# Reordering the expert stage and the outer norm of a decoder kernel on one core

### Which function is being tuned?

```
x = x + _L0_xattn_ref(_layernorm(x), ctx, ...)   # 16 heads; only the top 32 of 77 scores of a row are kept
x = x + _L0_ffn_ref(_layernorm(x), ...)          # 8 routed experts (best 2 by the router) and 2 shared ones
x = x + _L1_attn_ref(_layernorm(x), ...)         # windows of 128 with the window before, causal; then

# inside L1_attn, for z = _layernorm(x):
x1 = ln1(z + attention(z))                       # "inner norm"
out = ln2(x1 + relu(x1 @ ff1 + b1) @ ff2 + b2)   # "outer norm"

# one expert of L0_ffn
silu(xf @ w1) * (xf @ w3) @ w2
```

### What was edited?

In the expert stage the last down product of `older` moves ahead of the keys, values and queries of `soon`, and the copy of its result ahead of ScalarE's first relu (`drop_scalar`). The second set of kept scores of `now` moves from chunk 9 to chunk 10, and its exponentials to the end of the round. The expert norm's first half moves from VectorE to GpSimd, except for the last two batches, and GpSimd adds the experts' result to x before this. In the block stage the outer norm of batch p-3 moves, in rounds that have a `soon`, from before the value copy to the place that it has in the other rounds, behind the z of a later batch and before the sum.

```diff
--- before.py
+++ after.py
@@ -1590,13 +1590,12 @@
         if last:
             after(pe, s, last, "oT")
             token_out_tensor(k, s, s.oT, w_of(k, s.stage, "wo", KC), HI + 3).then_inc(*s.sig.up("x_out_ps"))
+        if older:
+            expert_down_tensor(k, pe, s, older, PAIRS_E - 1)
         if soon:
             context_kv_tensor(k, pe, s, soon, HI + 1)
             after(pe, s, soon, "zT")
             query_tensor(k, s, soon, s.zT, HI)
-        if older:
-            expert_down_tensor(k, pe, s, older, PAIRS_E - 1)
-        if soon:
             after(pe, s, soon, "k")
             after(pe, s, soon, "v_sb")
             after(pe, s, soon, "q")
@@ -1625,8 +1624,6 @@
                 all_scores_tensor(k, pe, s, soon, 1)
             if now and j == 4:
                 turn_tops_tensor(k, pe, s, now, HI, 3 * P)
-            if now and j == 9:
-                kept_scores_tensor(k, pe, s, now, 1)
             if last and j >= 3:
                 expert_turn_tensor(k, pe, s, last, j - 3)
             if last and j >= 5 and j % 2:
@@ -1635,6 +1632,8 @@
                 if soon:
                     after(pe, s, soon, "left", 2)
                 kept_scores_tensor(k, pe, s, now, 0)
+            if now and j == 10:
+                kept_scores_tensor(k, pe, s, now, 1)
 
 
 def expert_hidden_scalar(k, act, s, u, j):
@@ -1688,17 +1687,16 @@
             a(flat(s.oT), k.ps[:, HI + 2, :], ACT.Copy).then_inc(*s.sig.up("x_oT"))
         if older:
             expert_aT_scalar(k, act, s, older, PAIRS_E - 1)
+            experts(act, s, older, "out_ps")
+            if older.n:
+                act.wait_ge(*s.sig.at("done", 0, older.n - 1, 1))
+            a(flat(s.f.out), k.ps[:, 3, :], ACT.Copy).then_inc(*s.sig.up("f_out"))
         if now:
             drop_scalar(k, act, s, now, 0)
         if soon:
             context_kv_scalar(k, act, s, soon, HI + 1, True)
             context_kv_scalar(k, act, s, soon, HI + 1, False)
             query_scalar(k, act, s, soon, HI)
-        if older:
-            experts(act, s, older, "out_ps")
-            if older.n:
-                act.wait_ge(*s.sig.at("done", 0, older.n - 1, 1))
-            a(flat(s.f.out), k.ps[:, 3, :], ACT.Copy).then_inc(*s.sig.up("f_out"))
         if n == B:
             turned_z_scalar(k, act, one, first, HI)
         if last:
@@ -1721,10 +1719,12 @@
                 drop_scalar(k, act, s, now, 1)
                 if soon:
                     left_scalar(k, act, s, soon, 1)
-            if now and j in (7, 9):
-                turned_probs_scalar(k, act, s, now, j // 9)
             if last and j >= 3 and j % 2:
                 expert_aT_scalar(k, act, s, last, (j - 3) // 2)
+            if now and j == 7:
+                turned_probs_scalar(k, act, s, now, 0)
+        if now:
+            turned_probs_scalar(k, act, s, now, 1)
 
 
 def expert_norm_vector(k, dve, s, u, i):
@@ -1803,6 +1803,9 @@
         v.scalar_tensor_tensor(f.gate, f.kept, 0.5, over(f.rec), ALU.mult, ALU.mult).then_inc(*s.sig.up("f_gate"))
 
 
+SHARED_Z = (B - 2, B - 1)
+
+
 def expert_half_z_vector(k, dve, s, u):
     experts(dve, s, u, "norm", 13)
     k.nc.vector.tensor_scalar(s.f.z[:, 0, :], k.xs[:, SPARE + 2 * u.n, :], s.f.mv[:, 0, 0:1], s.f.rstd[:, 0:1],
@@ -1847,7 +1850,8 @@
     if last and at == DONE_AT:
         for i in range(13):
             expert_norm_vector(k, dve, s, last, i)
-        expert_half_z_vector(k, dve, s, last)
+        if last.n in SHARED_Z:
+            expert_half_z_vector(k, dve, s, last)
     if last and at in GATES_AT:
         expert_gates_vector(k, dve, s, last, GATES_AT.index(at))
 
@@ -1923,8 +1927,9 @@
 def expert_z_gpsimd(k, pool, s, u):
     experts(pool, s, u, "norm", 13)
     hold(k, pool, "gpsimd")
-    k.nc.gpsimd.tensor_scalar(s.f.z[:, 1, :], k.xs[:, SPARE + 2 * u.n + 1, :], s.f.mv[:, 1, 0:1], s.f.rstd[:, 1:2],
-                              ALU.subtract, ALU.mult).then_inc(*s.sig.up("f_z"))
+    for t in ((1,) if u.n in SHARED_Z else (0, 1)):
+        k.nc.gpsimd.tensor_scalar(s.f.z[:, t, :], k.xs[:, SPARE + 2 * u.n + t, :], s.f.mv[:, t, 0:1],
+                                  s.f.rstd[:, t:t + 1], ALU.subtract, ALU.mult).then_inc(*s.sig.up("f_z"))
 
 
 def expert_a_gpsimd(k, pool, s, u, j):
@@ -1944,12 +1949,12 @@
     pool.wait_ge(*s.norms.sig.at("n_step", 0, 0, 2 + RSQRT_STEPS))
     for n in range(B + 2):
         now, last, older, soon, later = neighbours(s.steps, n)
-        if last:
-            expert_z_gpsimd(k, pool, s, last)
         if older:
             x = x_at(k, older.n)
             experts(pool, s, older, "out")
             k.nc.gpsimd.tensor_tensor(x, x, s.f.out, ALU.add).then_inc(*s.sig.up("done"))
+        if last:
+            expert_z_gpsimd(k, pool, s, last)
         if n and soon:
             context_v_gpsimd(k, pool, s, soon)
             attended_bias_gpsimd(k, pool, s, soon)
@@ -2153,8 +2158,6 @@
             own_k_vector(k, dve, s, soon, 3)
         if last:
             mean_vector(k, dve, s, last)
-        if soon and p >= 3:
-            outer_norm_vector(k, dve, s, s.steps[p - 3])
         if soon:
             own_v_vector(k, dve, s, soon, 3)
         if last:
@@ -2171,7 +2174,7 @@
             constants_vector(k, one)
             dve.wait_ge(*k.loaded["L1_xattn"])
             own_v_vector(k, dve, one, own, HI + 3)
-        if p >= 3 and not soon:
+        if p >= 3:
             outer_norm_vector(k, dve, s, s.steps[p - 3])
         if p == B - 1:
             norms_part_vector(k, dve, one.norms, 0)
```

### What did one profiled run look like?

The page is one execution under the profiler, slowest core; times in us unless marked ns, Lnnn a source line. Parts: engine busy times, 40 slices in busy tenths (PEclk is TensorE's granted clock), DMA queues, the critical chain, the costliest instruction groups (busy, mean ns, idle before and its releaser), DMA issues.

```text
span 3210.6 us, 52264 instructions
## 1 busy us (share of the span) xinstructions
PE 2960.6 (92%) x20671; PEld 1965.0 (61%) x20671; DVE 1883.3 (59%) x6450; ACT 1238.5 (39%) x1935; POOL 446.1 (14%) x464
## 2 busy tenths in 40 slices
PE   7999999988988989978988899997999999998998
PEld 4666667865555546655555556565677667766653
DVE  5534333699999447765778768573333444434455
ACT  2222212336565433323333568553223333323443
POOL 0010000124343300000010346310000000000000
PEclk9999999989999999999999779899999999998999
DMA  3000000010000100000000010100000000000000
GB/s 127 1 1 1 1 0 1 1 52 2 2 1 1 34 32 1 2 5 2 1 1 10 19 35 24 44 2 27 1 0 1 1 1 1 1 1 4 6 1 27
DMA packets 22029, 37.76 MB, mean 12 GB/s; under 512 B 2132, under 2 KB 19733, under 8 KB 20760
## 3 DMA queue, kind: packets, MB, share of 16 engines
q1 hardware_dynamic: 20968, 34.02, 3.1%
q10 hardware_dynamic: 816, 0.39, 0.1%
HBM read 26.81 MB, written 2.10 MB: 9 GB/s over the span
## 4 chain that ended last, share of the span: by engine, by line
PE 77%; DVE 17%; ACT 4%; issue 2%; DMA 0%; DVEq 0%; SPq 0%; POOL 0%; ACTq 0%; POOLq 0%
PE ps L414 45%; DVE arena L567 4%; PE ps L619 2%; PE ps L3015 2%; PE ps L2323 2%; PE ps L515 2%; PE ps L3034 2%; PE ps L2277 2%; PE ps L685 2%; ACT arena L673 2%; PE ps L1557 2%; PE ps L726 2%; DVE arena L1891 2%; PE ps L552 1%; PE ps L2888 1%
## 5 line engine op out<-in xcount | busy, mean ns | idle before, releaser
L414 PE MATMUL ps<-weights,arena 128*128 128x256 f32 (+4 forms) x2480 | 696.6, 430 | 47.4 <-DVE arena L1772 21.9
L414 PEld LDWEIGHTS ps<-weights,arena 128*128 128x128 f32 (+1 forms) x2480 | 463.6, 197 | 211.4 <-issue 91.1
L414 PE MATMUL ps<-arena,weights 128*128 128x256 f32 (+4 forms) x1726 | 564.0, 475 | 14.6 <-DMA weights<-in_w_L_attn 5.9
L414 PEld LDWEIGHTS ps<-arena,weights 128*128 128x128 f32 (+1 forms) x1726 | 319.3, 193 | 220.1 <-issue 155.7
L414 PE MATMUL ps<-arena 128*128 128x256 f32 (+4 forms) x1618 | 428.3, 418 | 6.0 <-ACT arena L4549 1.5
L414 PEld LDWEIGHTS ps<-arena 128*128 128x128 f32 (+2 forms) x1618 | 299.4, 189 | 116.0 <-issue 75.1
L567 DVE TENSOR_REDUCE arena<-ps 128x16 f32<-128x1232 f32 (+2 forms) x96 | 179.1, 1865 | 145.9 <-PE ps L545 46.4
L673 ACT ACTIVATE arena<-ps 77x2048 f32<-77x2048 f32 (+1 forms) x112 | 210.1, 1876 | 128.4 <-PE ps L619 67.5
L1891 DVE MATCH_REPLACE8 arena<-arena 128x77 f32<-128x77 f32 x1024 | 214.4, 225 | 0.0
L2290 ACT ACTIVATE arena<-ps 128x1536 f32<-128x1536 f32 x128 | 185.7, 1452 | 72.1 <-PE ps L2279 65.6
L854 POOL TENSOR_TENSOR x<-x,weights 128x512 f32<-128x512 f32 x32 | 43.9, 1372 | 1213.9 <-DVE arena L820 1165.4
(11 more groups left out here) (410 smaller groups left out, 4458.1 us busy)
## 6 DMA issues: line engine op xcount, KB each, us to landing
arena<-arena SPq DMA_DIRECT2D x156, 32.0 KB
weights<-in_w_L_ffn SPq DMA_DIRECT2D x1, 3848.0 KB, 11.6
weights<-in_w_L_attn SPq DMA_DIRECT2D x1, 3840.0 KB, 15.0
weights<-in_w_L_xattn SPq DMA_DIRECT2D x3, 1024.0 KB, 6.3
weights<-in_w_L_ffn SPq DMA_DIRECT2D x1, 3072.0 KB, 9.8
x<-in_x SPq DMA_DIRECT2D x2, 1024.0 KB
weights<-in_w_L_xattn SPq DMA_DIRECT2D x1, 2048.0 KB, 7.3
out<-x SPq DMA_DIRECT2D x8, 256.0 KB, 2.2
```

The source lines that it names most:

```text
L414: ins = k.nc.tensor.matmul(out, lhsT, rhs, start=start and i == 0, stop=i == n - 1)
```

### What were the times without the change?

| | |
|---|---|
| time, median of three | 3212.31 us (3206.9 to 3212.62) |
| the profiled execution | 3212.31 us, span 3210.6 us |
| busy share of the span | PE 92%, PEld 61%, DVE 59%, ACT 39%, POOL 14% |
| chain that ended last, by engine | PE 77%, DVE 17%, ACT 4% |
| granted TensorE clock, mean | 0.961 |
| expert stage, 809 to 863 us | PE busy 48.62, DVE 51.21, ACT 32.27, POOL 22.22 us of 54; granted clock 0.97 |
| ACT L673 (exponentials) | x112, mean 1876 ns |

### What was expected?

VectorE's order of work, almost without a gap, was taken to decide the block stage. 3212 us plus 16 for the block stage and 0 to 1 for the expert stage gave 3229 us, range 3217 to 3242.

### Faster or slower?

The kernel now needs 1.0% more time.

The changed kernel takes 3246.03 us (median of four, 3242.64 to 3250.09) where the kernel before takes 3212.25: 33.8 us more, ratio 1.0105 with a 95% interval of 1.0092 to 1.0118. The forecast was 3229 us, slower by 17, with a range of 3217 to 3242: the direction held, the size did not, and the measured time lies above the range. The profiled execution has a span of 3239.2 us, 28.6 over the 3210.6 of before, and a mean granted clock of 0.956 (0.961 before).

What follows compares the result with a forecast made beforehand.

Steps and rivals of the forecast that it cites:

- The block stage's step: Block stage, p = 3 to 6: VectorE's wait for the values goes unfilled, norm follows the copy; +4.0 us a batch, +16 us.
- TensorE's lower clock behind the longer waits: Block stage: TensorE's longer wait may cost it clock as well; no size given.
- Expert stage near zero: Expert stage: gains and losses together move it by -0.2 to +0.5 us a batch, near 0 in sum.
- half of z off VectorE: Expert stage, VectorE's chain: six batches of eight give VectorE 0.41 us back.
- clock kept at the logits: Expert stage: TensorE's shorter wait for the logits may keep its clock for the matmuls behind; up to 0.7 us a batch.
- exponentials exposed before the second output product: Expert stage: later second kept scores stand right before outputs needing their exponentials, exposing about 0.9 us.
- the clock term: Expert stage, TensorE at the logits: a shorter wait may keep the clock, up to 0.7 us a batch.

### Why the prediction had the direction and half the size

The forecast was 3229 us, in a range of 3217 to 3242; measured were 3246.03, from 3212.25 before. The block stage's step, 16 us for a wait that is no longer filled, was right. Two steps failed: TensorE's lower clock behind the longer waits was named and put at nothing in the sum (5.0 us in the block stage), and the expert stage was put near 0 where it cost 7.5 us, most of it by a collision between VectorE and GpSimd and by a wait for exponentials.

**The main cause.** In the block stage VectorE has to wait for TensorE's values before it can copy them. Before the change 5.9 us of outer norm ran in that wait; after it the wait stands empty (4.70 us) and the norm is done behind it, ahead of the score reductions that the round turns on. The round grows by the empty wait less the 0.72 us that VectorE idled before the first reduction: 4.70 - 0.72 = 3.98 us, as measured. With the block stage's change alone the kernel took 3233.32 us and not 3210.77, 22.6 of the 33.8 us measured for the whole change. That it is the empty wait, and not the later sum, was shown from two sides: with the norm even behind the sum TensorE no longer waited for the sum, and the kernel was as slow (3234.43 us); with the values computed 2.06 us earlier, the undisturbed round fell from 33.58 to 31.5 us.

**Block stage, size in VectorE's program: right.** The prediction reckoned 4.0 us a round, from the time at which the values are ready and VectorE's work behind it (its own terms give 3.9). The round at full clock grew by 3.98 us; four such rounds make 16. The wait of 4.69 us was read from a round that had no outer norm, and is 4.69 to 4.70 us in each of the four rounds now.

**Block stage, clock: named, but not priced.** The prediction said that TensorE's longer wait may cost clock and put nothing for it into the sum. In three of the four rounds the granted clock fell to 0.90 to 0.95, and they took 1.1 to 2.5 us more than the round at full clock, 5.0 us in the profiled execution. After waits of 2.85 and 1.49 us with 0.63 us of transposes between them, eight matmuls took 2.09 us and not 1.14, and the next reduction waits for those. The Trainium skill, "TensorE: Matmul & The Clock Gate", Part 1, says that an idle TensorE goes back to half its clock, which is also its default; by that rule a wait in such a round is paid a second time in the matmuls behind it, and the trace agrees. In the expert stage of the kernel before, eight matmuls behind a 4.10 us wait took 5.41 us at a granted clock of 0.68, so the price was on show.

**Expert stage near zero: wrong.** The prediction summed the expert stage's gains and losses to -0.2 to +0.5 us a round; an undisturbed round grew by 1.08 us, and with the expert changes alone the kernel took 3218.25 us, 7.5 over before. The terms of an undisturbed round (they add up to 1.12 us):

| term, us a round | predicted | measured |
|---|---|---|
| half of z off VectorE | -0.41 | -0.41 |
| from the gates to the end of the third chunk (predicted: clock kept at the logits) | up to -0.7 | -0.44 |
| exponentials exposed before the second output product | +0.9 | +1.05 |
| VectorE held up by GpSimd's addition | not seen | +0.92 |

The term that was missing decides the sign. The change makes the experts' result ready earlier and has GpSimd add it to x before its z. That puts the addition beside VectorE's Newton steps, and a step of 0.16 us takes 1.09, since it ends with GpSimd's 1.09 us addition. It lies on the chain: norm, selection, gates, third expert chunk. With the addition behind the z again the step was 0.16 us in every round and the kernel 7.3 us faster. The Trainium skill, "SBUF — State Buffer", section "Who interferes with whom", says that a VectorE instruction with two SBUF inputs contends with a GpSimd instruction that reads SBUF, and that the one that comes second waits until the other has ended. The trace agrees: SCALAR_TENSOR_TENSOR reads y twice and starts 0.03 us behind the addition, while the MAX8 and MATCH_REPLACE8 that run beside the addition when it is moved back, each with one tensor to read, keep their pace (2.33 us for 16 MAX8).

The size of the clock term was luck. The prediction had TensorE wait less for the logits and so keep its clock. In fact TensorE ran the logits and the first expert chunk at half clock for 6.3 us, until so late that no wait was left, and the granted clock of the round was 0.94 where it was 0.97. The 0.44 us were gained because this stretch lay beside VectorE's selection, the second chunk was all but done by the time of the gates, and only the third stood behind them, at full clock.

The exponentials were seen rightly, and one run confirms them: with the second set of kept scores back in their old place the 1.00 us wait before the second output product was gone and the round was 54.09 us. What the prediction left out here too is the clock: behind this wait eight transposes took 1.81 and 1.84 us and not 1.09 in two of six rounds, which were 1.7 and 1.9 us longer than the undisturbed ones. With the scores put back all of these took 1.09 us, and that made up for all of the expert stage's loss (3207.97 us against 3210.77, no measurable difference), though the collision with GpSimd was still there.

**What stays open.** The two stages' parts add up to 30.1 us of 33.8; the rest is inside the intervals. Why the clock falls behind the exponentials' wait in some rounds and not in others is not shown. What the earlier down product brings by itself was not run, so it is not shown either that moving it is what sends TensorE to half clock at the logits. The expert changes with both repairs at once, the scores and the addition, were not run: by the terms above a round would be 0.85 us shorter than before (an estimate, 0.41 and 0.44 us).

### What carries over to other kernels?

In an engine that works in program order, look for a wait that is filled today: work that stands in it is free up to the length of the wait, and moving it behind costs that length, less what the engine idles before its next awaited result (here 4.70 - 0.72 us). A round of the same loop that lacks this work shows the bare wait. Then price the wait at the other end too, since TensorE may come back at half clock: here that added 5.0 us to 15.9. A wait that has gone from the profile is not always time gained; look at the granted clock of the engine that used to wait. And when an operation of GpSimd moves, look at which small steps of VectorE it will now run beside.

### What was not expected of the hardware?

A SCALAR_TENSOR_TENSOR of 128x2 elements, 0.16 us by itself, took 1.08 to 1.10 us in seven rounds of seven when a GpSimd TENSOR_TENSOR of 128x512 had started 0.01 to 0.03 us before it. Taking one addition out of its way gave back 0.93 us a round, although GpSimd did the same work a few us later.

TensorE's clock fell behind waits that look harmless. Behind a wait of 1.00 us (in one of the two cases with a second one of 0.72 us) eight transposes took 1.81 and 1.84 us and not 1.09 in two of six rounds, and behind three waits of 1.09, 0.75 and 0.69 us, with 0.81 and 0.66 us of matmuls between them, the logits and the first expert chunk ran at half clock for 6.3 us.
